# Graph network on one core: the node pass behind the attention dissolved into its two neighbours

**Profiler page.** How to read it: one execution, slowest core, us unless ns; L and a number is a source line. 1 busy time by engine, 2 the same in 40 slices (tenths; PEclk the granted TensorE clock), 3 DMA queues, 4 the chain that set the end, 5 groups by cost and what they waited for, 6 DMA issues and landing times. The chain is left out here.

```text
span 2884.8 us, 47495 instructions
## 1 busy us (share of the span) xinstructions
PE 2270.4 (79%) x11332; PEld 1768.9 (61%) x11332; DVE 1851.2 (64%) x4463; ACT 1344.9 (47%) x2443; POOL 1107.8 (38%) x1259
## 2 busy tenths in 40 slices
PE   4678876403799998997969996999999500699998
PEld 2355543202588886876858885888888400587886
DVE  7349011576677775877846664666666577666887
ACT  0222323402577776554635553444444333335776
POOL 2001112576555553776721112111111277324665
PEclk9798988555799999998989998999999855799999
DMA  7998897676566665787867773222222399546887
GB/s 215 232 247 216 221 289 230 198 215 191 176 202 199 198 198 192 144 141 143 157 188 244 244 235 110 88 81 80 85 82 67 109 361 349 191 159 218 272 266 229
DMA packets 294545, 552.64 MB, mean 192 GB/s; under 512 B 42182, under 2 KB 105610, under 8 KB 286138
## 3 DMA queue, kind: packets, MB, share of 16 engines
q1 hardware_dynamic: 232970, 408.45, 45.5%
q0 software_dynamic: 56832, 137.54, 19.9%
q10 hardware_dynamic: 4656, 5.64, 0.7%
HBM read 395.21 MB, written 183.18 MB: 201 GB/s over the span
## 5 line engine op out<-in xcount | busy, mean ns | idle before, releaser
L1245 PE MATMUL pM<-w_hi,xT_hi 128*128 128x512 f32 (+1 forms) x1606 | 674.7, 420 | 8.2 <-DVE rT_lo L1626 6.2
L1248 PE MATMUL pM<-w_hi,xT_lo 128*128 128x512 f32 (+1 forms) x1606 | 636.1, 396 | 0.0
L1247 PE MATMUL pM<-w_lo,xT_hi 128*128 128x512 f32 (+1 forms) x1606 | 635.2, 396 | 0.0
L1138 POOL DMA_INDIRECT rows<-rows_r,last_D x316 | 344.3, 1090 | 212.4 <-DMA rows_r<-rows 125.1
L1248 PEld LDWEIGHTS pM<-w_hi,xT_lo 128*128 128x128 f32 x1606 | 305.8, 190 | 72.5
L1245 PEld LDWEIGHTS pM<-w_hi,xT_hi 128*128 128x128 f32 x1606 | 306.3, 191 | 69.6 <-DVE rT_lo L1626 7.0
L1233 PE MATMUL pT<-ident,rows 128*128 128x128 f32 x1112 | 163.6, 276 | 234.3 <-DMA rows<-rows_x,gather_D 191.2
L1208 POOL TENSOR_TENSOR rstd<-ve,half 128x1 f32<-128x1 f32 x316 | 207.9, 658 | 352.1 <-DVE ve L1709 350.3
L1247 PEld LDWEIGHTS pM<-w_lo,xT_hi 128*128 128x128 f32 x1606 | 307.8, 192 | 52.7
L1501 ACT ACTIVATE rows<-y,nb,rstd 128x512 f32<-128x512 f32 x316 | 254.2, 806 | 120.5 <-DMA rows_x<-rows 66.5
L1233 PEld LDWEIGHTS pT<-ident,rows 128*128 128x128 f32 x1112 | 136.9, 143 | 261.9 <-issue 235.5
(11 more groups left out here) (307 smaller groups left out, 4654.1 us busy)
## 6 DMA issues: line engine op xcount, KB each, us to landing
rows<-rows_x SPq DMA_DIRECT2D x316, 256.0 KB, 4.2
bases<-in_L_gnn_basis_dram SPq DMA_DIRECT2D x64, 960.0 KB, 10.6
rows_x<-rows SPq DMA_DIRECT2D x237, 256.0 KB
rows_r<-rows SPq DMA_DIRECT2D x80, 256.0 KB
low_bc<-in_x_dram SPq DMA_DIRECT2D x79, 256.0 KB, 11.0
rows<-in_x_dram SPq DMA_DIRECT2D x79, 256.0 KB, 2.9
rows_a<-rows SPq DMA_DIRECT2D x79, 256.0 KB, 2.7
rows<-rows_a SPq DMA_DIRECT2D x79, 256.0 KB, 2.7
```

The lines of the kernel that those rows point to most:

```text
L1138: pool.indirect_dma_start(out=tile[:, ring.slot(p, step), 0:width], out_offset=None, in_=source, in_offset=bass.IndirectOffsetOnAxis(ap=ta ...
L1245: nc.tensor.matmul(dst[:, 0:width], hi[:, at], high_w(k), start=begin and k == 0, stop=False, skip_group_check=not begin)
L1247: nc.tensor.matmul(dst[:, 0:width], hi[:, at], low_w(k), start=False, stop=False, skip_group_check=not begin)
L1248: last = nc.tensor.matmul(dst[:, 0:width], lo[:, at], high_w(k), start=False, stop=k == k_tiles - 1, skip_group_check=not begin)
```

**Starting point.**

| | before |
|---|---|
| median of 3 runs | 2883.6 us (2881.72 to 2887.21) |
| profiled execution, its own time | 2886.64 us |
| its span in the trace | 2884.8 us |
| PE (TensorE) busy | 2270.4 us, 79% |
| DVE (VectorE) busy | 1851.2 us, 64% |
| ACT (ScalarE) busy | 1344.9 us, 47% |
| POOL (GpSimd) busy | 1107.8 us, 38% |
| DMA | 552.64 MB, mean 192 GB/s |

**Task.**

```python
x = _layernorm(x + _L0_gnn_ref(...))      # two graph convolutions
x = _layernorm(x + _L1_gnn_ref(...))      # two gated relational layers -> x2
# third layer: x3
qkv = x @ W_qkv.T + b_qkv                 # Q, K, V of 8 heads of 64
msg, _ = _attention_message(Q, K, V, senders, receivers, n_nodes)
x = _layernorm(x + msg @ W_ff.T + b_ff)
# fourth layer: mean over the incoming edges, two products, SiLU
h = mean @ W_l + b + x @ W_r
x = _layernorm(x + h * sigmoid(h))
```

**Patch.** Pass N6 and the table r5 are gone. N5 also makes, for every node, the row of x3 that the node would have without edges (x2 + b_ff - mean of b_ff; as x2 has mean zero, only the sum of squares is needed for its normalisation) and stores it to x3 beside x2. In each of its 79 tiles this is one add of 128x512 on GpSimd, one squaring with a sum on ScalarE, a small tensor_scalar and a pow on GpSimd, one scaling on VectorE, and one store of 256 KB. E5 presets the bank of the last product with the receiver's x2 row plus b_ff (on VectorE, where ScalarE copied b_ff before), so that its result is the sum to be normalised; it is normalised in place and scattered over x3 by an indirect DMA, in place of the store to r5. Only the last edge of each receiver is written to its node; other rows go to spare rows behind x3. The scatter list is made once in the preparation. The weights of E7 and N7, which were split between E5 and N6, are split when the key and value products of E5 are done.

```diff
 PASSES = {"E1": D_TILES, "N2": NODE_STEPS, "E2": D_TILES, "N3": NODE_STEPS,
           "E3": S_TILES, "E4": S_TILES, "N5": NODE_STEPS, "E5": D_TILES,
-          "N6": NODE_STEPS, "E7": D_TILES, "N7": NODE_STEPS}
+          "E7": D_TILES, "N7": NODE_STEPS}
...
+                def plain_sum(step, p=p):
+
+                    wait(pool, finished.done(p, step))
+                    if step.c >= 4:
+                        wait(pool, plain_done.free(p, step, 4))
+                    nc.gpsimd.tensor_tensor(plain[:, step.c % 4, :], outs[:, stored.slot(p, step), :], centred_bias, ALU.add)\
...
+                def plain_inverse(step, p=p):
...
+                    nc.gpsimd.tensor_scalar(plain_sq[:, s:s + 1], plain_sq[:, s:s + 1], 1.0 / DM, 1e-5, ALU.mult, ALU.add)\
+                        .then_inc(plain_var.sem, 1)
+                    wait(pool, plain_var.done(p, step))
+                    nc.gpsimd.tensor_tensor(plain_rs[:, s:s + 1], plain_sq[:, s:s + 1], half[:, 0:1], ALU.pow)\
+                        .then_inc(plain_rstd.sem, 1)
...
-                    unrolled(n, (0, inverse_std))
-                elif p == "N6":
-                    unrolled(n, (0, gathers), (4, inverse_std))
+                    unrolled(n, (0, inverse_std), (3, plain_sum), (4, plain_inverse))
...
+                    if p == "E5":
+                        unrolled(n, (0, gathers), (5, scatter), (4, inverse_std))
...
+                    nc.scalar.activation(prod[:, :], plain[:, s, :], ACT.Square, accum_out=plain_sq[:, s:s + 1])\
+                        .then_inc(plain_squared.sem, 1)
...
-                    pipelined(act, n, (0, take_high), (0, set_bank), (5, norm_out))
+                    pipelined(act, n, (0, take_high), (0, set_bank), (5, norm_out), (6, plain_square))
                 elif p == "E5":
...
+                    wait_all(act, stored.through("N5"))
+                    wait_all(act, plain_stored.through("N5"))
...
-                    pipelined(act, n, (0, take_high_pair), (0, set_query), (3, message_out), (3, set_out_ahead),
+                    pipelined(act, n, (0, take_high_pair), (0, set_query), (3, message_out), (4, norm_out),
                               (1, exponents), (0, keep_value), (0, set_value_ahead), (2, take_att_high),
                               (0, keep_key), (0, set_key_ahead))
-                elif p == "N6":
-                    pipelined(act, n, (6, norm_out))
...
+                def set_out(step, p=p):
+
+                    wait(dve, agg_in.done(p, step))
+                    wait(dve, evacuated.free(p, step, 1))
+                    nc.vector.tensor_tensor(pM[:, 3, :], agg[:, agg_in.slot(p, step), :], bff[:, :], ALU.add)\
+                        .then_inc(out_set.sem, 1)
+
+                def plain_scale(step, p=p):
...
+                    nc.vector.tensor_scalar(plain_out[:, plain_stored.slot(p, step), :], plain[:, s, :], plain_rs[:, s:s + 1], None,
+                                            ALU.mult).then_inc(plain_done.sem, 1)
...
-                    pipelined(dve, n, (2, statistics), (0, take_low), (2, variance), (1, add_sums), (2, add_epsilon), (3, shift))
...
+                    pipelined(dve, n, (2, statistics), (0, take_low), (2, variance), (1, add_sums), (2, add_epsilon), (3, shift),
+                              (8, plain_scale))
...
                     pipelined(dve, n, (1, multiply_qk), (1, score), (0, take_low_pair), (1, begin_peak), (1, running_peak),
-                              (2, attention_run), (1, shares), (2, take_att_low), (1, weigh_values))
-                elif p == "N6":
-                    pipelined(dve, n, (1, statistics), (3, shift), (1, variance), (0, sum_rows), (1, add_epsilon))
+                              (4, shift), (2, attention_run), (1, shares), (2, take_att_low), (2, set_out), (3, statistics), (3, variance),
+                              (3, add_epsilon), (1, weigh_values))
```

More of the change, by code:

```diff
@@ L387, in _ @@
             link(nc.vector.tensor_tensor(P.scatter[:, :], end_row[:, :], trash[:, :], ALU.add))
+            ids, last, row, spare = (a[:, 0:D_TILES] for a in (sorted_f["D"][:, 0, :], run_end, end_row, trash))
+            link(nc.vector.tensor_tensor(last, ps_look["D"][:, 0:D_TILES], ids, ALU.not_equal))
+            link(nc.vector.scalar_tensor_tensor(last, ids, 0.0, last, ALU.is_gt, ALU.mult))
+            link(nc.vector.scalar_tensor_tensor(row, ids, -1.0, spare, ALU.add, ALU.subtract))
+            link(nc.vector.tensor_tensor(row, row, last, ALU.mult))
+            link(nc.vector.tensor_tensor(P.scatter_D[:, :], row, spare, ALU.add))
             dve.wait_ge(flags_loaded, 32)
@@ L629, in _ @@
                              sorted_f["S"][:, :, :].rearrange("p a c -> p (a c)")[:, 1:1 + S_TILES], start=False, stop=True)
+            nc.tensor.matmul(ps_look["D"][:, 0:D_TILES], to_next[:, :], sorted_f["D"][:, 0, 0:D_TILES], start=True, stop=False)
+            nc.tensor.matmul(ps_look["D"][:, 0:D_TILES], to_first[:, :], sorted_f["D"][:, 0, 1:1 + D_TILES], start=False, stop=True)
             nc.tensor.transpose(ps_run[0:D_TILES, 0:128], sorted_f["D"][:, 0, 0:D_TILES], P.ident[:, :])
@@ L745 @@
 SCANNED = ("E1", "E2", "E3", "E4", "E7")
-GATHERS = ("N2", "N3", "N6", "N7")
+GATHERS = ("N2", "N3", "N7")
 GATHERED = ("E1", "E2", "E3", "E4", "E5", "E7")
 LOADED = tuple(p for p in PASSES if p not in GATHERED)
-SCATTERED = ("E3", "E4")
+SCATTERED = ("E3", "E4", "E5")
 RESIDUAL = {"N3": 0, "N5": 3, "N7": 2}
-NORMED = ("N3", "N5", "N6", "N7")
+NORMED = ("N3", "N5", "E5", "N7")
 class Tally:
@@ L838, in layers_block @@
         values, keep_rows = agg2[:, 0:2, :], agg2[:, 2:4, :]
+        plain, plain_out, centred_bias = agg, agg2, scan[:, 0, :]
         z = sb("z", [128, 4])
@@ L847, in layers_block @@
         rstd = sb("rstd", [128, 4])
+        plain_sq, plain_rs = sb("plain_sq", [128, 4]), sb("plain_rs", [128, 4])
+        bias_mean = sb("bias_mean", [128, 1])
         nb = sb("nb", [128, 4])
@@ L857, in layers_block @@
         scattered = Ring([sem(f"scattered{s}") for s in range(4)], SCATTERED)
-        agg_cleared, bias_row = sem("agg_cleared"), sem("bias_row")
+        agg_cleared = sem("agg_cleared")
         spare_filled = sem("spare_filled")
@@ L872, in layers_block @@
         sigmoid = Tally(sem("sigmoid"), ("E3", "E4"))
-        summed = Tally(sem("summed"), ("N2", "N3", "N6"))
+        summed = Tally(sem("summed"), ("N2", "N3"))
         product = Tally(sem("product"), TRANSPOSED, credit=2)
@@ L886, in layers_block @@
         shift_ready = Tally(sem("shift_ready"), NORMED)
-        finished = Tally(sem("finished"), ("N2", "N3", "N5", "N6", "N7"), credit=4)
+        finished = Tally(sem("finished"), ("N2", "N3", "N5", "E5", "N7"), credit=4)
+        plain_bias = sem("plain_bias")
+        plain_made, plain_squared, plain_var, plain_rstd, plain_done = (
+            Tally(sem(name), ("N5",)) for name in ("plain_made", "plain_squared", "plain_var", "plain_rstd", "plain_done"))
+        plain_stored = Ring([sem(f"plain_stored{s}") for s in range(4)], ("N5",))
         scored = Tally(sem("scored"), ("E5",))
@@ L957, in layers_block @@
                    ("E5", 0, square(par.W_ff), 4, DM, "N5"),
-                   ("N6", 1, square(par.W_l), 4, DM, "E5"), ("N6", 2, square(par.W_r), 4, DM, "E5")]
-        PLACE = {"N3": 3, "N5": 0, "E5": 0, "E7": 1, "N7": 2}
+                   ("E7", 3, square(par.W_l), 4, DM, "value"), ("E7", 2, square(par.W_r), 4, DM, "key")]
+        PLACE = {"N3": 3, "N5": 0, "E5": 0, "E7": 3, "N7": 2}
         Q_PLACE, K_PLACE, V_PLACE = 1, 2, 3
@@ L989, in split_weights_high @@
                 if after:
-                    wait(act, product.through(after))
+                    wait(act, (v_done if after == "value" else k_done).through("E5") if p == "E7" else product.through(after))
                 if after == "N3":
@@ L1006, in layers_block @@
                     "E4": scaled, "N5": transposed, "E5": transposed,
-                    "N6": summed, "E7": transposed, "N7": transposed}
+                    "E7": transposed, "N7": transposed}
         PT_USED = {p: scanned if p in SCANNED else split for p in TRANSPOSED}
-        AGG_USED = {"N2": summed, "N3": summed, "E5": transposed, "N6": summed, "N7": silued}
+        AGG_USED = {"N2": summed, "N3": summed, "N5": plain_done, "E5": out_set, "N7": silued}
         RES_USED = {"N3": y_ready, "N5": evacuated, "N7": y_ready}
@@ L1015, in layers_block @@
         STORES = {"E1": X.r1, "N2": X.g, "E2": X.r2, "N3": X.x1, "E3": X.a1, "E4": X.x1,
-                  "N5": X.x2, "E5": X.r5, "N6": X.x3, "E7": X.r6, "N7": out}
-        LOADS = {"N2": X.h, "N3": X.g, "N5": X.a1, "N6": X.x2, "N7": X.x3}
+                  "N5": X.x2, "E5": X.x3, "E7": X.r6, "N7": out}
+        LOADS = {"N2": X.h, "N3": X.g, "N5": X.a1, "N7": X.x3}
         STORE_LAG = {p: {"N5": 8, "N7": 9}.get(p, 7) for p in PASSES}
@@ L1049, in _ @@
                     if p != "N2":
```

(115 more changed lines are left out.)

**Estimate beforehand.** It took TensorE to bound the node and attention passes, and the DMA engines (0.96 busy) to fill the removed pass. Terms -170 + 12 + 8 + 10 = -140 us gave 2744 us; it forecast 2748 us, range 2715 to 2800.

**Effect.** The kernel now needs 5.0% less time.

The median fell from 2883.51 us to 2739.6 us (2735.48 to 2742.47 in 4 runs), a ratio of 0.9498 with a 95% interval of 0.9482 to 0.9515. The profiled execution of the kernel after took 2735.48 us, its span is 2733.7 us.

A forecast was written before the change was run, and what follows sets the result against it.

The forecast's parts named there:

- this stretch: The removed pass behind the attention pass: dropping its 190 us without TensorE work, less a seam, gains 170 us.
- a seam of 20 us: Where the removed pass stood: drain and first gather leave TensorE idle 20 us, as between the two passes in front.
- The moved work in the node pass: Node pass before attention: the added transfer, VectorE operation and GpSimd add cost 12 us.
- a fourth transfer: Node pass: another 256 KB per tile raises the DMA share from 0.70 to about 0.93, just short of the limit.
- The seam behind that pass: Between node pass and attention pass: the node pass's longer drain costs 8 us.
- The attention pass: Attention pass: VectorE's added work, about 1.8 us per tile, costs 0.25 us in each of 40 tiles, 10 us.
- the 2.06 us that it had to spare: Attention pass: weighted values end at 2007.09 us, TensorE takes them at 2009.15 us; this slack was called just enough.
- The sum: Whole kernel: gain and costs, -170 + 12 + 8 + 10, give -140 us, so 2744 us.
- The way in which the kernel could have been slower: Node pass: GpSimd's add takes about 4 us (+145 us), attention pass loses 40 us: about 2900 us; slower's chance 0.03.
- the prediction's bound of 0.69 us: Node pass: VectorE gains one operation of at most 0.69 us in 79 tiles, 55 us, and stays below the limit.

The follow-up runs named there:

- E5: Not a run: the attention pass, present in both kernels; first transpose to last product took 535.2 us before the change and 541.1 us after.
- E7: Not a run: the edge pass after the attention pass, present in both kernels; TensorE's wait before its first transpose was 190.6 us before, 14.6 us after.

**Why the prediction was right, and which of its terms were off.**

**The main cause** of the shorter time is that a whole pass without work for TensorE left the chain. From the last product of the attention pass to the first transpose of the next edge pass TensorE waited 190.6 us before and 14.6 us after, 176.0 us less. With that pass deleted from the kernel before and nothing put in its place the wait was 8.9 us and the time 2712.3 us, beside 2880.86 us for the kernel before: the pass alone is worth about 169 us, more than the whole gain, and the moved work gives back 27 us of it (2739.6 - 2712.3). The prediction had put 170 us for this stretch, from the pass's length of 190 us less a seam of 20 us taken from the pair of passes in front; the seam was 14.6 us. The 20 us were all of TensorE's idle time in a window of 38 us; its wait between those two passes was 16.4 us.

**The moved work in the node pass** was put at 12 us, on the argument that a fourth transfer would bring the DMA engines near their limit, and it measured 18.1 us (276.0 us for 257.9). The sign was right and the step behind it failed. Neither the DMA engines nor GpSimd set the longer tile; the load of the residual rows did, which VectorE adds to the product: it arrived too late for that add. In the trace it stands in SyncE's queue behind the store of the plain rows (the rows that the change adds in this pass), which waits for VectorE's scaling of an old tile, and that scaling follows an add of the same loop; one round of this took 6.87 us for two tiles, 3.43 us per tile where TensorE needs 3.2. The load was issued 4.3 us before its add, where it had been 6.3 us, and it landed in 4.0 us for 2.8. With the residual load issued one tile earlier, and nothing else changed, the pass took 256.1 us at a DMA share of 0.99 and the kernel 2721.2 us. So the whole of the cost inside the pass was a load issued too late, and one number undoes it. That the queue held the load back is read from the trace and was not tried by itself; by estimate, the longer landing alone would still have been in time with the 6.3 us of before.

**The seam behind that pass** was put at 8 us for the longer drain and measured 10.0 us (26.3 us for 16.4). With the additional rows left out it was 16.6 us. In the kernel after GpSimd does its last work on the plain rows until 1757.6 us, waits for VectorE's last scaling of them, and issues the first gather of the attention at 1759.1 us, 16.2 us behind the last product of the node pass; before, the node pass ended on GpSimd at 1735.4 us and the gather went at 1739.3 us, 6.5 us behind the last product, as soon as the last store had landed. In this kernel the gather has to wait for the scaling because the plain rows lie in the buffer that the gathers fill.

**The attention pass** was put at 10 us, 0.25 us in each tile, because VectorE's added work would use up just about the 2.06 us that it had to spare before TensorE wanted its result. The slack was judged rightly: 0.47 us of it were left, and two more operations of VectorE in each of its 40 tiles lengthened the pass by 33 us. The cost was judged wrongly, since work that fits in the slack costs nothing: up to the last full tile the pass took 515.7 us for 515.3. Nearly all of the 5.8 us that it lost lies in its drain, where the last tiles run without other work to hide behind. There TensorE waited 2.6 us for the weighted values, which had been 0.9 us, and 3.3 us for the new preset on VectorE, where it had waited 2.6 us for the low part of its operand. The twelve products behind this last wait took 5.5 us for 3.0: the granted clock was 0.50 of full speed (1.2 GHz) in them, and 1.00 (2.4 GHz) before.

**The sum** was -170 + 12 + 8 + 10 = -140 us, or 2744 us, and by the trace it was -176.0 + 18.1 + 10.0 + 5.8 = -142.1 us. The forecast of 2748 us (range 2715 to 2800) stood 4 us above that sum without a reason given; 2739.6 us were measured. That the sum came within some 2 us was partly luck: the removed stretch gave 6 us more than its term, the node pass took 6 us more than its own, and the seam and the attention pass missed by 2 and by 4 us in opposite directions. The way in which the kernel could have been slower, a GpSimd add of about 4 us, was far off: it took 1.28 us for 128x512.

**What to carry to other kernels.**

A pass that leaves the limiting engine with nothing to do is worth its whole length less one seam, and its work is nearly free where it fits in the slack of passes that this engine holds; count that slack in one tile, from the end of the other engine's result to the instruction that takes it, and not by busy shares. Where one queue issues loads and stores in turn, a new store that waits for a late stage can hold back every load behind it: when such a store is added, issue the loads that the pipeline waits for some tiles earlier. Charge moved work to the drain first, where nothing hides it: here two drains took 16 of the 34 us that the moved work cost by the trace.

**What the runs showed of the hardware that was not expected.**

The core's DMA engines carried four 256 KB transfers per tile at a share of 0.99 and 328 GB/s and still held nothing up, once the loads were issued early enough: the residual load landed in 4.6 us there (4.0 in the kernel after, 2.8 before) and was issued 7.0 us before its add (4.3 and 6.3). A share near 1 was thus no sign of a limit in this stretch; how long before its use a load was issued, beside its landing time, decided.

GpSimd's add of 128x512 float32 took 1.28 us beside 0.69 us for VectorE's, 1.9 times as long. The Trainium skill, GPSIMD Engine Reference, section "Elementwise — side-by-side cycle accounting", gives 1.96 times for 2048 elements; the trace, at 512 elements, is near that. VectorE's scaling of the same tile by a column took 0.48 us (its add and its statistics 0.69), so the prediction's bound of 0.69 us for it was 0.21 us too high. The Trainium skill, VectorE: DVE Perf Modes, section "The perf-mode tier table (the rule you actually need)", puts a float32 `tensor_scalar` on SBUF at twice the rate of a `tensor_tensor` for 2048 elements; at 512 elements the trace shows 1.4 times.
